# Earlier second input and gate weights, an own queue order for the last attention batch, and earlier expert biases in an audio-tower kernel

**Trace summary.** The page is one execution under the profiler, slowest core; times in us unless marked ns, Lnnn a source line. Parts: engine busy times, 40 slices in busy tenths (PEclk is TensorE's granted clock), DMA queues, the critical chain, the costliest instruction groups (busy, mean ns, idle before and its releaser), DMA issues.

```text
span 713.7 us, 15478 instructions
## 1 busy us (share of the span) xinstructions
PE 622.6 (87%) x4625; PEld 513.6 (72%) x4626; DVE 378.8 (53%) x1259; ACT 287.0 (40%) x691; POOL 256.0 (36%) x336
## 2 busy tenths in 40 slices
PE   1574989998998999899889788999999999999991
PEld 1454757667675776767566687999999999999981
DVE  3446478787877877873724440443344434444340
ACT  2153527163352725416150101544554445544440
POOL 2002134443637435362622330233333333333331
PEclk9996999999998999989875969999999999999996
DMA  4400162101111011010100682233332233323324
GB/s 129 120 21 0 34 263 64 47 27 45 45 49 45 23 39 30 16 44 18 45 17 23 171 210 70 36 52 52 49 47 47 51 52 51 45 46 52 52 30 140
DMA packets 38013, 42.79 MB, mean 60 GB/s; under 512 B 8877, under 2 KB 34789, under 8 KB 37804
## 3 DMA queue, kind: packets, MB, share of 16 engines
q1 hardware_dynamic: 23100, 25.23, 12.5%
q0 software_dynamic: 14160, 16.53, 12.3%
q10 hardware_dynamic: 720, 0.60, 0.3%
HBM read 27.17 MB, written 17.42 MB: 62 GB/s over the span
## 4 chain that ended last, share of the span: by engine, by line
PE 71%; DVE 8%; POOL 6%; issue 5%; DMA 4%; ACT 4%; POOLq 0%; ACTq 0%; DVEq 0%
PE ps L1597 15%; PE ps L1580 10%; PE ps L1585 6%; PE ps L1382 6%; PE ps L1408 5%; PE ps L1445 5%; PE ps L1291 5%; PE ps L1341 4%; DMA x_area<-in_x 3%; POOL rstd L576 3%; PE ps L1313 2%; PE ps L1613 2%; PE ps L1479 2%; DVE area L1003 2%; DVE stats L939 2%
## 5 line engine op out<-in xcount | busy, mean ns | idle before, releaser
L1597 PE MATMUL ps<-w,wide 128*128 x648 | 116.7, 330 | 4.0 <-issue 1.9
L881 ACT ACTIVATE area<-store 128x1158 f32 x54 | 63.1, 1170 | 123.0 <-DVE wide L1253 122.3
L1597 PEld LDWEIGHTS ps<-w,wide 128*128 128x128 f32 x648 | 103.9, 190 | 9.8 <-issue 9.7
L637 POOL DMA_INDIRECT total<-wide,dest x54 | 84.2, 1560 | 25.1 <-issue 13.4
L1580 PE MATMUL ps<-wide,area 128*128 128x128 f32 x648 | 82.6, 278 | 2.7 <-ACT wide L888 2.7
L1580 PEld LDWEIGHTS ps<-wide,area 128*128 128x128 f32 x648 | 80.5, 194 | 3.0 <-ACT area L881 2.9
L573 POOL TENSOR_TENSOR minus<-fill,mv 125x3 f32<-125x3 f32 x32 | 12.3, 384 | 188.7 <-DVE mv L944 188.5
L1270 DVE SCALAR_TENSOR_TENSOR wide<-ps,gate_of,x_area 128x192 f32<-128x192 f32 x54 | 22.6, 418 | 103.1 <-PE ps L1597 103.1
L362 POOL TENSOR_TENSOR idle<-idle 1x1 f32<-1x1 f32 x62 | 11.3, 183 | 166.3 <-DVE wide L1270 149.1
L1253 DVE TENSOR_SCALAR wide<-ps,area 128x128 f32<-128x128 f32 x162 | 46.9, 345 | 44.6 <-issue 35.4
L602 POOL DMA_INDIRECT routed<-x,slots x48 | 59.4, 1237 | 17.4 <-issue 17.4
(11 more groups left out here) (165 smaller groups left out, 1127.8 us busy)
## 6 DMA issues: line engine op xcount, KB each, us to landing
x_area<-routed SPq DMA_DIRECT2D x54, 129.5 KB
w<-in_w POOLq DMA_DIRECT2D x1, 4608.0 KB, 15.2
x_area<-in_x SPq DMA_DIRECT2D x8, 562.5 KB
store<-in_w SPq DMA_DIRECT2D x8, 384.0 KB, 5.2
total<-resid SPq DMA_DIRECT2D x8, 281.2 KB
out_rows<-total SPq DMA_DIRECT2D x1, 2250.0 KB, 9.1
store<-in_w SPq DMA_DIRECT2D x16, 96.0 KB, 5.4
total<-wide,dest POOLq DMA_INDIRECT x54, 3.5
```

Of the source, the lines that this page charges most:

```text
L637: nc.gpsimd.indirect_dma_start(total, bass.IndirectOffsetOnAxis(ap=dest[p][:, 0:1], axis=0), yo[p][:, :], None, compute_op=ALU.add).then_i ...
L881: nc.scalar.activation(w1[p], store[:, ds(e, 1), :].rearrange("p o w -> p (o w)"), ACT.Copy).then_inc(w1_sb.sem, 1)
L1597: last = mm(ps[6 + p][:, 0:D], hid[p][:, m, :], w2[:, ds(e, 1), m, :].rearrange("p o d -> p (o d)"), start=(m == 0), stop=(m == FC - 1))
```

**Starting point.**

| What | Value |
|---|---|
| median time | 717.1 us |
| profiled execution: its time, its span | 715.59 us, 713.7 us |
| PE, DVE, ACT, POOL busy | 87%, 53%, 40%, 36% |
| chain that ended last: PE, DVE, POOL | 71%, 8%, 6% |
| PE busy, 10 to 30 us | 5.37 of 20 us |
| PE busy, 50 to 60 us; granted clock | 0.05 of 10 us; 0.67 |
| granted clock, 370 to 390 us | 0.50 |
| granted clock, 398 to 408 us; 412 to 420 us | 1.00; 0.50 |
| DMA, 0 to 30 us | 128 to 137 GB/s |

**Task.**

```python
# token mixer: x (8, 750, 192)
h = depthwise_conv7(x) + b_dw
h = relu(w_pw @ h + b_pw)
h = max_pool2(h)                      # 375 positions
y = real(fft2(h))                     # over positions and channels
h = layernorm(y) * gamma + beta
# attention, 12 heads of 16, on xn = layernorm(h)
q, k, v = silu(xn @ Wq), silu(xn @ Wk), silu(xn @ Wv)
energy = (q @ k.T) * exp(log_slope * (n - m)) * (n >= m)
o = (energy @ v) * sigmoid(xn @ Wg1 @ Wg2)
h = h + layernorm(o @ Wo) * ln_w + ln_b
# mixture of experts: 8 experts, 192 -> 768 -> 192, the best two per token
x2 = layernorm(h)
top_vals, top_idx = top_k(x2 @ Wg + bg, 2)
h = h + sum_k softmax(top_vals)_k * (relu(x2 @ W1[e_k] + b1[e_k]) @ W2[e_k] + b2[e_k])
```

**Change tried.**

- The load of batch 1 goes into the last six tiles of `resid`, which nothing has written yet, without a wait for the transposes of batch 0, and its place in the queue is ahead of the pointwise weights and the Fourier tables. Each parity of batches has a semaphore of its own.
- The product `w_g1 @ w_g2` and its copy go from the begin of the third `run` to the end of the second. PE waits for the copy only after the first transposes of batch 2. The `keep_clock` there has 35 products instead of 18.
- The last `run` but one, in which only `b` (batch 7) and `c` (batch 6) are left, has an order of its own on PE, ACT, DVE and POOL.
- In the last `run` the first `keep_clock` has 46 products instead of 30.
- The transpose of `b1` stands ahead of the `keep_clock` before the experts, which has 50 products instead of 72.

```diff
@@ -257,7 +257,7 @@
         w2_in = event("w2_in", 16)
         b2_in = event("b2_in", 16)
         empty_in = event("empty_in", 16)
-        x_in = event("x_in", 16)
+        x_in = [event(f"x_in{p}", 16) for p in range(2)]
         zeroed = event("zeroed")
         zeroed_d = event("zeroed_d")
         tables = event("tables")
@@ -439,6 +439,10 @@
             for j in range(MAXTILES - 2, MAXTILES):
                 run(j, j % 2, j // 2)
 
+        def x_of(b):
+
+            return resid[:, NT - XT:NT, :] if isinstance(b, int) and b == 1 else x_rows[:, :, :]
+
         def full(t):
             return t[tuple(slice(None) for _ in t.shape)]
 
@@ -476,20 +480,20 @@
 
         @block.sync
         def _(sp):
-            def load_x(b):
-                if begun(b - 1):
+            def load_x(b, p):
+                if begun(b - 1) and not (isinstance(b, int) and b == 1):
                     sp.wait_ge(xT_ps.sem, xT_ps.count(b - 1))
-                sp.dma_start(x_rows[:, :, :], a["x"][ds(b, 1)].rearrange("o (t p) d -> p (o t) d", p=CH)
-                             ).then_inc(x_in.sem, 16)
-
-            load_x(0)
+                sp.dma_start(x_of(b), a["x"][ds(b, 1)].rearrange("o (t p) d -> p (o t) d", p=CH)
+                             ).then_inc(x_in[p].sem, 16)
+
+            load_x(0, 0)
             for dst, src in consts_w:
                 sp.dma_start(full(dst), src).then_inc(in_w.sem, 16)
+            load_x(1, 1)
             for dst, src in consts_p:
                 sp.dma_start(full(dst), src).then_inc(in_p.sem, 16)
             for dst, src in consts_a:
                 sp.dma_start(full(dst), src).then_inc(in_a.sem, 16)
-            load_x(1)
             for dst, src in consts_d:
                 sp.dma_start(dst if isinstance(dst, bass.AP) else full(dst), src).then_inc(in_d.sem, 16)
             for dst, src in consts_b:
@@ -499,7 +503,7 @@
 
             def run(x_, a_, b, c, p):
                 if x_ is not None and not (isinstance(x_, int) and x_ < 2):
-                    load_x(x_)
+                    load_x(x_, p)
                 if c is not None:
                     sp.wait_ge(resid_sb.sem, resid_sb.count(c))
                     sp.dma_start(total[ds(c * S, S), :].rearrange("(t p) d -> p t d", p=CH),
@@ -613,6 +617,13 @@
             def run(x_, a_, b, c, p):
                 if first(b):
                     pool.wait_ge(tables.sem, 1)
+                if x_ is None and a_ is None and b is not None:
+                    inverse_std(c, 2, cvar_sb, crstd_sb, 0)
+                    inverse_std(c, 3, cvar_sb, crstd_sb, 1)
+                    decay_q(b)
+                    decay_k(b)
+                    scatter(c)
+                    return
                 do(c, inverse_std, 2, cvar_sb, crstd_sb, 0)
                 do(c, inverse_std, 3, cvar_sb, crstd_sb, 1)
                 do(b, decay_q)
@@ -820,9 +831,26 @@
                 if first(a_):
                     act.wait_ge(in_p.sem, in_p.count(0))
                 if first(b):
-                    gate_weights()
                     act.wait_ge(zeroed.sem, 3)
                     act.wait_ge(head_of_sb.sem, head_of_sb.count(0))
+                if x_ is None and a_ is None and b is not None:
+                    keep_xnT(b, 0)
+                    keep_xnT(b, 1)
+                    keep_q(b, 0)
+                    keep_v(b, 0)
+                    norm_o(c)
+                    keep_q(b, 1)
+                    keep_k(b, 0)
+                    keep_v(b, 1)
+                    keep_v(b, 2)
+                    keep_k(b, 1)
+                    norm_x2(c)
+                    keep_k_tok(b)
+                    keep_x2T(c, 0)
+                    keep_x2T(c, 1)
+                    keep_gate(b, 0)
+                    keep_gate(b, 1)
+                    return
                 do(x_, keep_xT, 0, 0, p)
                 do(x_, keep_xT, 0, 1, p)
                 do(x_, first_tap, 0, p)
@@ -850,6 +878,7 @@
                 do(a_, keep_sine)
                 if first(a_):
                     decay_tables()
+                    gate_weights()
                 do(b, keep_k, 1)
                 do(b, keep_k_tok)
                 do(a_, norm_y)
@@ -1146,6 +1175,23 @@
                 if first(c):
                     dve.wait_ge(in_c.sem, in_c.count(0))
                     dve.wait_ge(zeroed.sem, 3)
+                if x_ is None and a_ is None and b is not None:
+                    stats_o(c)
+                    scale_o(c)
+                    add_resid(c)
+                    stats_r(c)
+                    decay_chunk(b, 0)
+                    repeat_x2(c)
+                    decay_chunk(b, 1)
+                    keep_state(b, 0)
+                    choose(c)
+                    keep_state(b, 1)
+                    place(c)
+                    decay_chunk(b, 2)
+                    apply_gate(b, 0)
+                    apply_gate(b, 1)
+                    apply_gate(b, 2)
+                    return
                 do(a_, tap, 1, 4, 1 - p)
                 do(a_, tap, 1, 5, 1 - p)
                 do(a_, tap, 1, 6, 1 - p)
@@ -1282,7 +1328,6 @@
                 for half in range(2):
                     last = mm(ps[2 + half][0:HD, 0:D], w_g1[:, half, :], w_g2[:, :], start=True, stop=True)
                 last.then_inc(wg_ps.sem, 1)
-                pe.wait_ge(wg_sb.sem, wg_sb.count(0))
 
             def keep_clock(products):
 
@@ -1290,16 +1335,16 @@
                 for _ in range(products):
                     mm(ps[7][:, 0:128], ident[:, :], ident[:, :], start=True, stop=True, skip_group_check=True)
 
-            def transpose_x(b, half):
+            def transpose_x(b, half, p):
                 if half == 0:
-                    pe.wait_ge(x_in.sem, x_in.count(b))
+                    pe.wait_ge(x_in[p].sem, (b - p) * 8 + 16)
                 for u in range(2):
                     g = 2 * half + u
                     if shared("A", "xT", g, b):
                         pe.wait_ge(*drained("A", "xT", g, b))
                     for t in range(XT // 2):
                         last = tr(bank("A", "xT", g)[0:HD, CH * t:CH * (t + 1)],
-                                  x_rows[:, XT // 2 * u + t, HD * half:HD * (half + 1)], ident[0:CH, 0:CH])
+                                  x_of(b)[:, XT // 2 * u + t, HD * half:HD * (half + 1)], ident[0:CH, 0:CH])
                     last.then_inc(xT_ps.sem, 1)
 
             def pointwise(b, g, p):
@@ -1502,15 +1547,41 @@
                     pe.wait_ge(ident_in.sem, ident_in.count(0))
                 if first(c):
                     pe.wait_ge(in_c.sem, in_c.count(0))
-                if first(b):
-                    pe.wait_ge(in_b.sem, in_b.count(0))
-                    gate_weights()
-                do(x_, transpose_x, 0)
+                if x_ is None and a_ is None and b is not None:
+                    output(c, 0)
+                    transpose_xn(b, 0)
+                    transpose_xn(b, 1)
+                    output(c, 1)
+                    queries(b, 0)
+                    values(b, 0)
+                    queries(b, 1)
+                    keys(b, 0)
+                    values(b, 1)
+                    values(b, 2)
+                    keys(b, 1)
+                    score(b, 0)
+                    transpose_x2(c, 0)
+                    transpose_x2(c, 1)
+                    transpose_k(b)
+                    score(b, 1)
+                    router(c)
+                    chunk_state(b, 0)
+                    gates(b, 0)
+                    chunk_state(b, 1)
+                    rank(c)
+                    attend(b, 0)
+                    score(b, 2)
+                    attend(b, 1)
+                    gates(b, 1)
+                    attend(b, 2)
+                    return
+                do(x_, transpose_x, 0, p)
                 do(c, output, 0)
                 if first(b):
-                    keep_clock(18)
+                    pe.wait_ge(wg_sb.sem, wg_sb.count(0))
+                    keep_clock(35)
                 do(b, transpose_xn, 0)
-                do(x_, transpose_x, 1)
+                do(x_, transpose_x, 1, p)
                 do(c, output, 1)
                 do(b, transpose_xn, 1)
                 if first(a_):
@@ -1531,12 +1602,15 @@
                 do(b, values, 1)
                 do(b, values, 2)
                 if c is not None and b is None:
-                    keep_clock(30)
+                    keep_clock(46)
                 do(c, transpose_x2, 0)
                 do(c, transpose_x2, 1)
                 do(a_, dft_sine)
                 do(c, router)
                 do(a_, dft_cosine)
+                if first(a_):
+                    pe.wait_ge(in_b.sem, in_b.count(0))
+                    gate_weights()
                 do(b, keys, 1)
                 do(b, score, 0)
                 if c is not None and b is None:
@@ -1558,11 +1632,11 @@
 
             pe.wait_ge(counts_sb.sem, counts_sb.count(B - 1))
```

(6 more changed lines are left out.)

**Estimate beforehand.** PE was taken to set the end in the unchanged steady loop, with gains where it waits in order at both ends of the first half: 18 + 8 + 2 + 4.5 = 32.5 us less, so 684 us, between 673 and 699.

**Outcome.** Change in run time: -4.3%.

The changed kernel takes 684.41 us, the median of 4 runs (681.71 to 687.36); beside it the kernel before takes 716.91 us. The ratio is 0.957, with a 95% interval from 0.952 to 0.963. The profiled execution takes 681.71 us, its span is 679.9 us, 33.8 us less than before. It is the fastest of the four, at a mean granted clock of 0.959; the other three had 0.945 to 0.950, so the trace shows the change somewhat better than its median, which is 32.5 us less.

The account below looks back on a forecast made before the run.

Parts of the forecast that it names:

- Batch 1 early: Start: batch 1 lands near 13 us, transposes and identities end before 23.7, everything behind moves up by about 12 us.
- The tables: Start: the Fourier tables, now queued behind batch 1, land by about 26.6 us, ahead of their use near 30.
- The slow case: Tables after 42 us, start gains nothing, 33 added products at two places at half clock: about 728 us; slower over 1%: 0.02.
- Identities and gate weights: Start: with gate weights ready, the 35 products run inside the chain of norms; another 6 to 7 us go.
- the other places: Gains outside the start: 8 us at batch 7's attention, 2 in the last run, 4.5 before the experts.
- Own order for batch 7: Batch 7's attention: last keys, listed ahead of batch 6's norms and router, about 9 us less; counted as 8 us.
- the wait for the choice of experts: Batch 7's attention: after the keys, PE waits for the choice of experts in the new order; 8 us counted.
- Last run: 46 products cover the wait for the last norm; router and ranks run at clock 1.00 instead of 0.50, worth 2 us.
- Ahead of the experts: First expert product came late because b1 stood behind 72 products; now the first rows set it: 4 to 5 us.
- The start: Batch 1's earlier landing, about 12 us, and identities with gate weights ready, 6 to 7 us: together about 18 us.

**Why the sum was right and two of its terms were not.**

The main cause of the 33.8 us that the span lost is the start of the pipeline: 18.42 us, up to the first pointwise product of batch 1. Of these, 12.65 us come from the earlier landing of batch 1 and 5.77 us from identity products that no longer lie on the chain and gate weights that are ready in time.

- **Batch 1 early, forecast about 12 us: right.** It landed at 14.6 us, not near 13 as forecast, at no cost, since the convolution of batch 0 ended only at 23.4. With its load put back behind the Fourier tables, spare buffer kept, it landed at 27.0 us, the first pointwise product came 12.3 us later, and the kernel took 696.52 instead of 684.41 us (0.975 against 0.957 of the kernel before beside it). What pays is the place in a busy queue. Issuing the load 5.25 us sooner than before, behind the same transfers, brought nothing. By the Trainium skill ("DMA: Bandwidth & Descriptors", "Queues, rings and completion order") descriptors on a DMA engine are consumed in ring order; the run with the load put back agrees, with 20.2 us from issue to landing behind the tables. The tables were in time, as forecast: the first product with them started at 30.04 us. The slow case, tables after 42 us, did not come. Its 728 us do not follow from its own terms either: 717 us, less the 14.5 of the other places, plus 15, are about 718.
- **Identities and gate weights, forecast 6 to 7 us: 5.77, a little less.** Before, 5.24 us of identity products ran after the norm was ready, on the chain. With the gate weights put back and no identities at all, only 1.74 us of the gain was lost, so the larger part, 4.03 us, was simply that they left the chain. That they keep the clock up was worth at most the 1.74 us there: without them the granted clock was 0.50 from 42 to 54 us, and the pointwise products behind it took 3.95 us, no longer than with them.
- **Own order for batch 7, forecast 8 us because its keys no longer wait behind batch 6's norms and router: the step that failed in kind.** The stretch from the output product of batch 6 to that of batch 7 shortened by 11.9 us between the two traces. The keys did come as forecast, 9.25 us sooner counted from batch 6's output product (11.49 against 20.74 us after it), and the wait for the choice of experts was 0.49 us, but the order was not all of it. Undoing the order in the changed kernel costs 9.35 us up to batch 7's output product, but 7.7 of these are PE's busy time over the same 212 records, 33.03 against 25.34 us, at a granted clock of 0.77 against 1.00. With the old order and its waits filled by identities the clock stayed at 1.00 and the stretch took 33.15 instead of 37.87 us: half is the clock, which the forecast left out of this term. This split rests on one trace of each kernel.
- **The give-back, not in the forecast: 3.1 us.** Batch 7's attention ended 31.4 us earlier, but batch 6's scatter on POOL began only 24.1 us earlier (361.68 against 385.75). When the statistics of batch 7 were done at 370.65 us, POOL was busy with it until 373.8. In the old order it sat waiting for them. What held the scatter up was a pause of 3.72 us between its third and fourth transfer, where the others stood 0.2 to 0.3 us apart. Without the pause the scatter would have ended near 370.4 us (an estimate, 373.8 less 3.42), before the statistics. The order thus traded a wait on PE for one on POOL, and at the counts product it is 0.67 us ahead of the old order with filled waits; the two kernels take 684.41 and 683.07 us (0.957 and 0.953 of the kernel before, run beside each), which are not told apart.
- **Last run, forecast 2 us from a clock of 1.00 in the router and the ranks: failed, 0.47 us.** The 46 products were to cover the wait for the last norm. Their records, 92 in all, ended at 379.64 us, but the norm, late by the give-back, made PE wait another 3.13 us; the clock from 384 to 392 us was 0.55 and the router took 2.28 us instead of 2.69. Without the own order nothing held the norm back, the identities ended just ahead of the transposes, and the router took 1.60 us. Even there the ranks behind it ran at a clock of 0.50, as before the change, and from the transposes to the counts product it took 7.69 us instead of 8.84. So the 2 us were too much even with the wait covered.
- **Ahead of the experts, forecast 4 to 5 us because b1 stood behind 72 products: 4.72, right in size, but b1's place had no part.** With b1 behind 50 products the first expert product came 17.67 us after the counts product, with b1 ahead of them 18.26, before 22.98. The first rows, for which PE waits last, set it now, and the 22 products fewer are the gain. How b1 ahead of 72 products would have done was not run.

The sum, 32.5 forecast and 33.8 measured in the profiled execution (32.5 between the medians), came out because the batch-7 term was too small, 8 against 11.9, by about what the give-back, 3.1, and the shortfall of the last run, 1.5, took away. That they cancel is luck. The start is not: there both the mechanism and the size were right.

**What to carry to other kernels.**

Ask of a filler product where its last record ends against the event that the engine waits for: behind it, it lies on the chain; far ahead of it, the clock can fall again before the real work, as it did here when PE waited 3.13 us more. When a stretch gets shorter, compare its busy time over the same records before and after first; if the busy time changed, the clock did it, and filling the waits may bring as much as a new order. An order that brings one engine forward must be read on every engine that the next stage needs, as an in-order queue elsewhere (here a scatter) can give it back. The own order with its waits filled as well was not tried.

**What had not been expected of the hardware.**

- PE's clock fell though its waits were short, none above 0.7 us where it fell. In the old order with two waits filled, PE was busy 3.12 of 4 us and then 3.34 of 4 us, and the granted clock went from 0.98 to 0.50; with five filled it was busy 4.00 of 4 us in the same place and stayed at 1.00. The own order is no guarantee either. In the run with batch 1 behind the tables, whose own order was intact, the clock fell to 0.50 in it and the stretch took 34.25 instead of 28.52 us; with b1 behind its identities it fell too, and the stretch took 30.85 us. The loss of the run with batch 1 behind the tables is thus not the queue's alone. Nor does PE's busy share alone tell: in the changed kernel PE was busy 3.08 and then 2.42 of 4 us from 346 to 354 us, and the clock stayed at 1.00. What decides between the two is not shown here. The Trainium skill ("TensorE: Matmul & The Clock Gate", "What's actually happening") says that a gate sets the clock by how busy PE has been; the run with five waits filled agrees, and how busy is busy enough is not shown by these runs.
- In all eight traces, the fourth of the six scatters of batch 6 started 3.6 to 3.9 us after the third had ended, and the others of that batch 0.3 us after the one before. Before the change the pause lay at 390 us, ahead of the experts' weight loads, which therefore do not cause it; what does is not known.
